# Reading a block's expert number at the head of the block instead of one block ahead

## The diff under test

In gate_up, the value_load of the next block's number, between the gate half (f = 0) and the up half (f = 1), goes away. Instead each routed block loads its own number ahead of its first matmul, behind the wait for xt_ready. The wait for owner_ready moves from the up half of the last shared job before the blocks to the start of the first block.

```diff
                 r = i - EARLY
                 if r == 0:
+                    pe.wait_ge(owner_ready, 1)
                     for e in range(E):
                         pe.wait_ge(w_e[e], 80)
                 if tile_of(i) is None:
                     pe.wait_ge(xt_ready, r + 1)
+                    owners[r] = pe.value_load(owner[0:1, r:r + 1], min_val=0, max_val=E - 1)
                 for f in range(2):
-                    if f == 1 and 0 <= r + 1 < NBLK:
-                        if r + 1 == 0:
-                            pe.wait_ge(owner_ready, 1)
-                        owners[r + 1] = pe.value_load(owner[0:1, r + 1:r + 2], min_val=0, max_val=E - 1)
                     for k in range(2):
```

## The computation

```python
def _expert(x, Wg, Wu, Wd):
    return jax.nn.silu(x @ Wg.T) * (x @ Wu.T) @ Wd.T
shared = _expert(x, Wg_s, Wu_s, Wd_s)
logits = jnp.einsum('bsh,eh->bse', x, Wr) + rb
probs = jax.nn.sigmoid(logits)
scores, idx = jax.lax.top_k(probs, TOP_K)
cw = (jax.nn.one_hot(idx, E_ROUTED, dtype=x.dtype) * scores[..., None]).sum(-2)
out = shared
for e in range(E_ROUTED):
    out = out + cw[..., e:e + 1] * _expert(x, Wg[e], Wu[e], Wd[e])
...
x = x + jnp.tanh(g_xattn[0]) * _L0_xattn_ref(_layernorm(x, axis=-1), ctx_768, ...)
x = x + jnp.tanh(g_ffn[0]) * _L0_ffn_ref(_layernorm(x, axis=-1), ...)
```

## Where the time went without the edit

| | before |
|---|---|
| median of 3 | 1180.16 us (1178.23 to 1184.08) |
| profiled execution: time, span | 1180.16 us, 1178.4 us |
| TensorE busy, mean granted clock | 1095.5 us (93%), 0.957 |
| DVE / ACT / GpSimd busy | 657.3 / 570.7 / 136.2 us |
| gate and up matmuls of routed blocks (L1039) | 312 of 593 ns, 140.3 us |
| down matmuls of routed blocks (L1058) | 312 of 381 ns, 74.1 us |

### Profiler output for the unedited kernel

How to read it: one execution, slowest core, us unless ns; L and a number is a source line. 1 busy time by engine, 2 the same in 40 slices (tenths; PEclk the granted TensorE clock), 3 DMA queues, 4 the chain that set the end, 5 groups by cost and what they waited for, 6 DMA issues and landing times. The chain is left out here.

```text
span 1178.4 us, 15206 instructions
## 1 busy us (share of the span) xinstructions
PE 1095.5 (93%) x5534; PEld 534.8 (45%) x5534; DVE 657.3 (56%) x895; ACT 570.7 (48%) x1056; POOL 136.2 (12%) x156
## 2 busy tenths in 40 slices
PE   4879999999999999999999999978869999999983
PEld 2433335434434433534433433435536666666652
DVE  4598776886676787677797685103412222222245
ACT  2107776776676776567777577623111111111110
POOL 4500000020000002000000003200550000000055
PEclk9859999999999999999999999859989999999998
DMA  9753505531505532505333501005820111111125
GB/s 314 114 93 38 60 1 61 102 46 16 61 1 60 96 39 30 61 1 60 38 41 45 59 3 59 5 5 174 321 94 18 45 45 45 46 45 45 36 72 151
DMA packets 51129, 78.08 MB, mean 66 GB/s; under 512 B 10993, under 2 KB 36210, under 8 KB 51058
## 3 DMA queue, kind: packets, MB, share of 16 engines
q1 hardware_dynamic: 45184, 66.87, 29.9%
q0 software_dynamic: 3072, 8.39, 2.2%
q10 hardware_dynamic: 2802, 1.85, 0.6%
HBM read 32.34 MB, written 16.52 MB: 41 GB/s over the span
## 5 line engine op out<-in xcount | busy, mean ns | idle before, releaser
L521 ACT ACTIVATE probs<-ring_ps 128x512 f32<-128x512 f32 (+1 forms) x832 | 443.4, 597 | 184.4 <-PE ring_ps L651 179.9
L755 DVE TENSOR_REDUCE mpart<-s_ps 128x2 f32<-128x1024 f32 x384 | 457.9, 1219 | 100.4 <-PE s_ps L638 98.9
L651 PE MATMUL ring_ps<-qst,kst 64*128 64x512 f32 (+1 forms) x832 | 233.8, 471 | 3.7 <-ACT probs L521 3.1
L666 PE MATMUL pv_ps<-probs,vp 128*32 128x512 f32 (+2 forms) x1664 | 226.2, 617 | 0.7 <-ACT probs L521 0.7
L638 PE MATMUL s_ps<-kst,qst 63*128 63x512 f32 (+1 forms) x1024 | 194.2, 419 | 11.8 <-DVE mpart L755 11.6
L651 PEld LDWEIGHTS ring_ps<-qst,kst 64*128 64x128 f32 (+1 forms) x832 | 102.4, 183 | 216.5 <-ACT probs L521 98.8
L962 ACT ACTIVATE s_sb<-gu_ps 128x512 f32<-128x512 f32 x55 | 32.8, 597 | 277.6 <-PE gu_ps L1039 277.6
L1039 PE MATMUL gu_ps<-wgu,xbT 128*128 x312 | 140.3, 593 | 0.0
L638 PEld LDWEIGHTS s_ps<-kst,qst 63*128 63x128 f32 x1024 | 95.6, 194 | 90.6 <-DVE mpart L755 68.9
L1168 DVE TENSOR_TENSOR h_sb<-s_sb,gu_ps 128x512 f32<-128x512 f32 x55 | 37.8, 687 | 174.8 <-ACT s_sb L962 174.8
L430 POOL COPY rspread<-rden 128x512 f32<-128x512 f32 x16 | 9.8, 612 | 674.6 <-DVE rden L798 674.6
(11 more groups left out here) (128 smaller groups left out, 712.2 us busy)
## 6 DMA issues: line engine op xcount, KB each, us to landing
kst<-parts SPq DMA_DIRECT2D x64, 200.5 KB, 4.4
kst<-parts SPq DMA_DIRECT2D x64, 100.2 KB, 4.2
sorted_x<-zeros SPq DMA_DIRECT2D x1, 4992.0 KB, 19.7
xb<-sorted_x SPq DMA_DIRECT2D x39, 128.0 KB, 2.2
sorted_y<-ysb SPq DMA_DIRECT2D x39, 128.0 KB, 1.7
qst<-parts SPq DMA_DIRECT2D x64, 64.0 KB, 4.2
wgu<-in_WgT SPq DMA_DIRECT2D x16, 256.0 KB, 7.9
wgu<-in_WuT SPq DMA_DIRECT2D x16, 256.0 KB, 8.1
```

Of the source, the lines that this page charges most:

```text
L521: nc.scalar.activation(probs[0:w, m % NPB, h, :], ring_ps[0:w, bank(("st", idx)), :], ACT.Exp, scale=SCALE).then_inc(exp_done, 1)
L651: nc.tensor.matmul(ring_ps[0:w, bank(("st", idx)), :], kst[u % NKB][rows, h // 2, mt * P:mt * P + w], qst[u % NKB][rows, h // 2, :], start ...
L666: last = nc.tensor.matmul(pv_ps[32 * h:32 * h + c1 - c0, :], values[:, c0:c1], probs[0:w, m % NPB, h, :], start=(mt == 0), stop=(mt == MT ...
L755: nc.vector.tensor_reduce(mpart[:, heads, t, q], s_ps[:, n % NSP], AX.X, ALU.max).then_inc(s_free, 1)
```

## Timing with the edit

Slower: a run takes 1.1% more time than it did.

| | before | after |
|---|---|---|
| median | 1178.66 us (6 runs) | 1192.99 us (6 runs, 1190.25 to 1197.11) |
| ratio to before | | 1.0111, 95% interval 1.009 to 1.0134 |
| profiled execution: time, span | 1180.16, 1178.4 us | 1195.82, 1194.1 us |
| mean granted clock | 0.957 | 0.953 |

The kernel is slower by 1.1 to 1.2%, 13 to 14 us: the two medians are 14.3 us apart, a ratio of 1.0122, and the ratio in the table, taken over more executions (31 of the changed kernel), gives 13 us. The direction was forecast; the time, 1202 us within 1194 to 1208, was not: the loss is about two thirds of the 21.8 us.

What follows compares the result with a forecast made beforehand. The prediction took TensorE to set the pace of the 39 routed blocks, 5.82 us each. 1180.2 us plus 21.8 (38 blocks times 0.6, 22.8 us, less about 1 us regained) gave 1202 us, 8 times in 10 within 1194 to 1208.

Steps and rivals of the forecast that it cites:

- the 21.8 us: Routed blocks: the whole forecast loss, 22.8 us for 38 blocks less about 1 us back from xb waits; slower 0.93.
- the load in series behind the wait: Head of each routed block: the chain ending in xbT goes on through the load, with no other work queued past 906.79.
- The length of the load: Between a block's two address pairs before the change: the load holds the sequencer for about 0.67 us.
- The prediction's counter-argument: The 0.8 us between address pairs is a full queue, load under 0.2 us; time stays at 1180 us; no change 0.05.
- how much of the 0.67 us the block feels: Each routed block: at most 0.19 us between address and weight load is slack; price 0.48 to 0.67 us, likeliest 0.6.
- The waits given back: Routed blocks that now wait for their xb transfer: about 1 us comes back.
- The first block: First routed block: hides its load, since the down matmuls there run until 883.5, leaving 38 blocks that pay.

## Review

### Why the kernel became slower, and why by less than forecast

**The cause.** The value load stands behind the wait for xbT, the transposed rows of the block, and so in series in a chain with almost no slack: gate and up matmuls, ACT s_sb, DVE h_sb, DVE xbT, the load, then the next gate matmuls. Each of 38 blocks then takes 6.28 us in place of 5.82, 17.5 us in all, of which some came back from other waits. Moving only the load ahead of that wait, in the same block, brought the time back to that of the kernel before (1175.55 us beside 1177.32, ratio 0.998) and the period of a block to 5.82 us. This mechanism, the load in series behind the wait with TensorE running dry meanwhile, was forecast rightly. It isn't a matter of using a register soon after loading it: with the next block's number loaded at the same place behind the wait, the period stayed at 6.28 us. The Trainium skill, Perfetto Trace Analysis, "Sequencer-only Instruction (DRAIN, etc)", says that the sequencer turns to the next instruction only once it is through with such a one. The trace of that last run agrees: the addresses, whose register had been loaded one block ahead, were computed only at 932.6 us, after the load's read (932.0), register work (932.3) and bounds check (932.5).

**The length of the load.** The prediction read 0.67 us from a gap between two address computations in the kernel before. That was right: with the load done twice in a row, each block took 0.66 us more. The prediction's counter-argument, that the gap was a full queue and the load itself under 0.2 us, falls with it.

**The step that failed: how much of the 0.67 us the block feels.** The prediction looked for slack in one place only, between the address and the first weight load, allowed at most 0.19 us there and took 0.6 us as the likeliest price, 22.8 us for 38 blocks. Measured were 0.46 us, below its lowest bound of 0.48, and 17.5 us. So 0.20 us of the 0.66 was absorbed. It has two parts, both read from the weight loads of one block, before and then after (start us, us, of the transposes of h and of the third gate weights):

```profile
904.62 0.36 PEld L1047 LDWEIGHTS ht_ps<-ident,h_sb 128*128 128x128 f32 x3 [0.29 <-issue]
...
907.43 0.19 PEld L1039 LDWEIGHTS gu_ps<-wgu,xbT 128*128 128x128 f32 x1 [0.24 <-issue]
```

```profile
902.83 0.36 PEld L1045 LDWEIGHTS ht_ps<-ident,h_sb 128*128 128x128 f32 x3 [0.29 <-issue]
...
906.10 0.19 PEld L1037 LDWEIGHTS gu_ps<-wgu,xbT 128*128 128x128 f32 x1 [0.24 <-issue]
```

The first gate weights loaded 2.17 us behind the start of the transposes before (904.62 to 906.79), and 2.73 us after (902.83 to 905.56): 0.56 us later, 0.10 us less than the load's 0.66. The address was ready that much before TensorE took the weights: from its computation to the weight load were 0.19 us before (906.6 to 906.79) and under 0.1 us after (905.5 to 905.56). The second part was not thought of. Before, with down matmuls still under way, the third weight load came 0.64 us behind the first (906.79 to 907.43). After, with TensorE idle, it came 0.54 us behind it (905.56 to 906.10). That gives back another 0.10 us: 0.56 - 0.10 = 0.46. The likely reading is that the first weights used to be loaded early and their matmul had to wait; no run varied this alone. The Trainium skill, TensorE: Matmul & The Clock Gate, in the table ahead of "What a matmul computes", says that TensorE's queue pulls weight loads ahead of matmuls in flight; the trace before agrees, with gate weights loading at 906.79 while the down matmuls' span runs to 907.16. The end of a matmul in the trace is modelled, so the spacing of the weight loads carries this argument, not the overlap of 0.37 us.

**The waits given back.** About 1 us was foreseen to come back from waits for xb, the transfer of a block's rows; 2.7 us did. Before, the routed blocks took 2.7 us more than 38 undisturbed periods, with 4 waits for xb in the trace; after, it has two short ones, 0.3 us together, which the blocks behind them made good. With the load moved ahead of the wait for xbT, at 5.82 us a block, 2.4 us of it were there again, with 4 waits. This fits that a slower block leaves its transfer the time that it lacked; no run set the transfer apart.

**The clock in the first block.** After the change the first block began at the lower clock (0.50, 1.2 GHz, from 886 to 887 us; before, 1.00 from 884 us), and the second followed after 6.56 us in place of 6.28: 0.3 us of loss that the prediction didn't have. With the next block's number loaded behind the wait, the clock was at 1.00 from 883 us and the second block followed after 6.18 us, so these 0.3 us are no part of the load's price.

**The sum.** 17.5 - 2.7 + 0.3 us is, within rounding, the 15.0 us by which the routed blocks grew in the profiles (223.88 to 238.89 us). On the six-run median of before, 1178.66 us, that gives 1193.7 us; measured were 1192.99. The forecast of 1202 missed by 9 us: 5.3 from the block's price, 1.7 from the waits, 1.5 from a starting value (1180.16) that more runs brought down, less 0.3 for the clock; the rest, under 1 us, is within the spread of the runs.

**The first block.** It was forecast to hide its load behind the down matmuls of the shared expert's job, and did: it loaded its number at 883.8 us, computed its address at 884.7 and loaded its weights only at 886.00, when those matmuls let it.

### What to carry to other kernels

A scalar loaded into TensorE's sequencer cost nothing here while matmuls were queued ahead of it, and 0.46 of its 0.66 us when it stood behind the semaphore that ends last; a second one there cost its whole length. Put it ahead of that wait: one block ahead and in the same block measured alike. When you price a delay that lands on a nearly full engine, subtract every small lead that the engine's own overlap had: here the address and the early weight load gave 0.2 of 0.66 us, three tenths of the term.

### What the runs showed of the hardware

- One value_load with bounds is a read of 0.30 us, register work of 0.15 us and a check of 0.02 us, in all 0.66 us of the sequencer with the gaps; a second one in a row adds another 0.66 us.
- The sequencer computed addresses from a register loaded long before only once the value load ahead of them was through (932.6 us, behind a load begun at 932.0).
- The third weight load came 0.54 us behind the first when TensorE was idle, and 0.64 us behind it when it was busy, so that here a delay of the first weight load cost about 0.1 us less than its length.
- The landing of one 128 KB store, on which the final gathers wait, took 3.59 us in the kernel before and 1.68 us in the changed one; with the load ahead of the wait or done twice it was 1.68 us, with the next block's number 3.29 us. It moves the total by up to 1.9 us and doesn't follow the place of the load.
